# A fused audio block: the linear term of L1 attention in one bf16 product a head, and attention pieces gathered at seven places a stage

**Profiler page.** How to read it: one execution, slowest core, us unless ns; L and a number is a source line. 1 busy time by engine, 2 the same in 40 slices (tenths; PEclk the granted TensorE clock), 3 DMA queues, 4 the chain that set the end, 5 groups by cost and what they waited for, 6 DMA issues and landing times.

```text
span 629.1 us, 21769 instructions
## 1 busy us (share of the span) xinstructions
PE 618.5 (98%) x9757; PEld 365.1 (58%) x9757; DVE 556.0 (88%) x1073; ACT 536.4 (85%) x805; POOL 19.9 (3%) x26
## 2 busy tenths in 40 slices
PE   7999999999999999999999999999999999999997
PEld 7655655655556555655556555665566555664553
DVE  6989899999997799989997899998997799889653
ACT  3999969987999689977999689968999599986672
POOL 2010001000100000000100000001000000001000
PEclk9999999999999999999999999999999999999999
DMA  6000000000000000000000000000000000000001
GB/s 229 3 3 2 2 3 2 2 2 3 2 3 1 2 3 3 3 2 3 2 3 2 2 3 2 2 2 3 2 2 2 2 3 3 2 2 3 1 2 34
DMA packets 3644, 5.50 MB, mean 9 GB/s; under 512 B 2400, under 2 KB 2912, under 8 KB 3424
## 3 DMA queue, kind: packets, MB, share of 16 engines
q1 hardware_dynamic: 2832, 2.72, 1.4%
q10 hardware_dynamic: 720, 1.41, 0.7%
HBM read 3.60 MB, written 0.52 MB: 7 GB/s over the span
## 4 chain that ended last, share of the span: by engine, by line
PE 89%; DVE 8%; DMA 2%; issue 1%; ACT 0%; ACTq 0%; POOL 0%; DVEq 0%
PE ps L1215 65%; PE ps L1255 5%; DVE D L372 5%; PE ps L1243 3%; PE ps L1185 3%; PE ps L1193 3%; DMA const<-cols 2%; PE ps L1235 1%; PE ps L1205 1%; PE ps L1361 1%; PE ps L1311 1%; PE ps L1325 1%; PE ps L1375 1%; PE ps L1198 1%; PE ps L1176 1%
## 5 line engine op out<-in xcount | busy, mean ns | idle before, releaser
L1215 PE MATMUL ps<-D,hot 128*32 128x256 f32 x8064 | 455.0, 380 | 1.4 <-DVE D L372 1.0
L1215 PEld LDWEIGHTS ps<-D,hot 128*32 128x32 f32 x8064 | 252.2, 110 | 187.0 <-issue 23.7
L371 ACT ACTIVATE D<-qn,neg_x 128x1024 f32<-128x1024 f32 x211 | 224.0, 1145 | 10.8 <-PE ps L1215 10.5
L371 ACT ACTIVATE D<-xc,neg_x 128x1024 f32<-128x1024 f32 x202 | 215.4, 1152 | 16.6 <-PE ps L1215 16.4
L372 DVE TENSOR_SCALAR D<-xc,neg_x 128x1024 f32<-128x1024 f32 x310 | 209.7, 750 | 1.8 <-PE ps L1215 1.2
L372 DVE TENSOR_SCALAR D<-qn,neg_x 128x1024 f32<-128x1024 f32 x301 | 203.4, 750 | 2.0 <-PE ps L1215 1.6
L432 ACT ACTIVATE A<-ps,neg_xw 128x128 f32<-128x128 f32 x128 | 44.9, 366 | 6.7 <-PE ps L1235 5.4
L821 DVE TENSOR_TENSOR V<-ps,row 128x512 f32<-128x512 f32 x32 | 20.6, 686 | 9.3 <-PE ps L1193 9.2
L432 ACT ACTIVATION_READ_ACCUMULATOR A<-ps,neg_xw 128x1 f32 x128 | 26.6, 208 | 0.0
L1255 PE MATMUL ps<-AT,V 128*64 128x128 f32 x256 | 26.4, 285 | 0.0
L780 DVE TENSOR_SCALAR xc<-ps,const,inv_wk 128x256 f32<-128x256 f32 x32 | 15.2, 538 | 11.9 <-PE ps L1185 6.0
(11 more groups left out here) (182 smaller groups left out, 332.4 us busy)
## 6 DMA issues: line engine op xcount, KB each, us to landing
const<-cols SPq DMA_DIRECT2D x1, 1099.0 KB, 11.3
const<-cols ACTq DMA_DIRECT2D x1, 640.0 KB, 9.8
xc<-x_t SPq DMA_DIRECT2D x1, 520.0 KB, 7.8
row<-rows ACTq DMA_DIRECT2D x1, 512.0 KB, 11.6
out<-D SPq DMA_DIRECT2D x4, 128.0 KB, 2.0
xc<-x_t SPq DMA_DIRECT2D x2, 130.0 KB, 2.6
xc<-x_t SPq DMA_DIRECT2D x1, 260.0 KB, 5.7
row<-rows ACTq DMA_DIRECT2D x1, 149.0 KB, 5.9
```

Source lines behind the costliest of these rows:

```text
L371: return nc.scalar.activation(dst, qn[S % 2][:, :, b, :], ACT.Relu, bias=minus_x)
L1215: ins = nc.tensor.matmul(R(S)[32 * g:32 * g + 32, hd, :], hot[:, hd, at:at + 32], D[:, n % SLOTS, g, hd * GC:(hd + 1) * GC], start=False, ...
```

**Old kernel.**

| | before |
|---|---|
| time, median of 3 | 631.13 us |
| profiled execution | 631.03 us, span 629.1 us |
| TensorE (PE) busy | 618.5 us, 98% |
| VectorE (DVE) busy | 556.0 us, 88% |
| ScalarE (ACT) busy | 536.4 us, 85% |
| GpSimd (POOL) busy | 19.9 us, 3% |
| granted TensorE clock | 1.00 |
| distances (L1215), PE busy | 455.0 us |

**Task.**

```python
# v = x @ wqv_w.T + wqv_b -> q, vf, vb [b, tok, 8, 64];   k = x[:, :, None, :] * wk
# a[b, s, t, h] = -sum_w |q[b, s, h, w] - k[b, t, h, w]| / sqrt(64)
a = jnp.concatenate([a, jnp.zeros((b, 1, t, h), a.dtype)], axis=1)
a = jax.nn.softmax(a, axis=1)[:, :t]
bf = jnp.einsum('bsdh,bshw->bdhw', a, vf)
bb = jnp.einsum('bdsh,bshw->bdhw', a, vb)
o = (bf + bb).sum(axis=2).reshape(b, t, d)
y = o * jax.nn.sigmoid(1.702 * o)
return x + (y @ fanin_w.T + fanin_b)
```

**Patch.** The row of each head is now formed three times in `row_w` (three groups of 8 partitions in each block of 32). ScalarE makes a bf16 copy `lin_hi` beside `lin_row`; three VectorE instructions (`split_rows`) turn the three copies into the exact bf16 parts of the value, `lin3`; and `linear_part` of stages 1 to 7 is a bf16 product with `spread3`, whose 32 rows a head hold three ones. Stage 0 keeps the float32 product. In program order, TensorE's transpositions, mixes and projections between sets move: they stood behind eleven sets of a stage (2, 4 to 13) and now stand behind six (4, 7, 8, 10, 11, 13), with the linear part the seventh place. Stage 6 keeps its `linear_rows` behind set 12, and stage 7, without projections for a next stage, goes from ten places to six. Some VectorE work moves too.

```diff
@@ build
+        row_hot3 = sb("row_hot3", [P, NH])
+        spread3 = sb("spread3", [P, NH, P], BF16)
+        lin_hi = sb("lin_hi", [P, GC], BF16)
+        lin3 = sb("lin3", [P, GC], BF16)
@@ act_pieces
-            four = ... else k in ((14,) if S == 1 else (4, 9, 14))
+            four = ... else k in ((14,) if S == 1 else (0, 9, 14))
@@ gpsimd
+            pool.wait_ge(row_hot_ready, 1)
+            nc.gpsimd.tensor_copy(spread3[:], row_hot3[:].unsqueeze(2).to_broadcast([P, NH, P])).then_inc(spread3_ready, 1)
@@ scalar, save_rows
+                if G > 1:
+                    act.wait_ge(lin3_ready, G - 1)
+                if G:
+                    nc.scalar.activation(lin_hi[:], ps[:, bank, 0:GC], ACT.Copy).then_inc(hi_ready, 1)
@@ vector
+            def split_rows(G):
+
+                dve.wait_ge(hi_ready, G)
+                dve.wait_ge(row_ready, G + 1)
+                step(nc.vector.scalar_tensor_tensor(out=lin_row[:], in0=lin_hi[:], scalar=cst("less_hi"), in1=lin_row[:],
+                                                    op0=ALU.mult, op1=ALU.add))
+                step(nc.vector.tensor_copy(lin_hi[:], lin_row[:]))
+                nc.vector.scalar_tensor_tensor(out=lin3[:], in0=lin_hi[:], scalar=cst("less_mid"), in1=lin_row[:],
+                                               op0=ALU.mult, op1=ALU.add).then_inc(lin3_ready, 1)
...
+            nc.vector.tensor_reduce(row_hot3[:], ident.rearrange("p (r q n) -> p n r q", r=TQ, n=NH)[:, :, :, 0:3], AX.XY,
+                                    ALU.add)
...
@@ vector, stage 0
+                        if k == 12:
+                            affine(2, 0)
                         if k == 14:
                             conv_variance(2)
+                            affine(2, 1)
+                            affine(2, 2)
                         if k == 15:
                             save_q(1, 1, 6)
+                            split_rows(1)
@@ vector, later stages
-                        if k == 14:
+                        if k == (14 if S + 1 == NG else 15):
                             save_v(S, 1, (side(S, 1), side(S, 2)), 0)
                         if k == 15:
+                            if S + 1 < NG:
+                                split_rows(S + 1)
                             save_v(S, 0, (side(S, 0), side(S, 3)), 1)
@@ vector, stage 1
                         if k == 0:
-                            affine(2, 0)
-                            affine(2, 1)
-                            affine(2, 2)
-                        if k == 1:
                             prelu(2, 0)
                             prelu(2, 1)
+                        if k == 1:
                             norm_stats(2)
                             norm_aggregate(2)
@@ vector, tail
             router_weights(2)
+            router_parts(2)
             weigh(7)
             finish(0)
-            router_parts(2)
@@ tensor, linear_part
+                if G:
+                    pe.wait_ge(spread3_ready, 1)
+                    pe.wait_ge(lin3_ready, G)
+                hot_rows, terms = (spread3, lin3) if G else (spread, lin_row)
-                        nc.tensor.matmul(R(G)[:, 2 * r + odd, :], spread[rows, 2 * r + odd, :], lin_row[rows, :],
+                        nc.tensor.matmul(R(G)[:, 2 * r + odd, :], hot_rows[rows, 2 * r + odd, :], terms[rows, :],
@@ tensor, stages 1 to 7
-                        if k in (2, 4, 6, 8):
-                            transpose_a(S - 1, k // 2 - 1)
-                        if k in (5, 7, 9, 11):
-                            mix(S - 1, (k - 5) // 2)
+                        for j in {4: (0, 1), 7: (2,)}.get(k, ()):
+                            transpose_a(S - 1, j)
+                        for j in {7: (0, 1), 11: (2, 3)}.get(k, ()):
+                            mix(S - 1, j)
+                        if k == 7:
+                            pe.wait_ge(e_ready, 4 * S)
+                            if S in (1, 2, 4):
+                                transpose_x(S // 2 + 2)
...
+                        if k == 8:
...
+                            transpose_a(S - 1, 3)
...
-                            if k == 12:
+                            if k == 13:
                                 pe.wait_ge(q_ready, 2 * (S + 1) + 4)
                                 project_v(S, 1, (side(S, 1), side(S, 2)))
```

More of the change, by code:

```diff
@@ L41 @@
 COLS = {}
-for _k, _names in enumerate(([("conv_w", TAPS), ("conv_c", 1), ("gamma_c", 1), ("beta_c", 1), ("alpha_c", 1), ("wk", NH), ("bq", NH),
+for _k, _names in enumerate(([("conv_w", TAPS), ("conv_c", 1), ("gamma_c", 1), ("beta_c", 1), ("alpha_c", 1), ("less_hi", 1), ("less_mid", 1), ("wk", NH), ("bq", NH),
                 ("ident", P), ("wq", 4 * 2 * C),
@@ L244, in build @@
         row_psum, row_ready, spread_ready = sem("row_psum"), sem("row_ready"), sem("spread_ready")
+        hi_ready, lin3_ready, spread3_ready = sem("hi_ready"), sem("lin3_ready"), sem("spread3_ready")
         qp_ready, q_ready = sem("qp_ready"), sem("q_ready")
@@ L271, in act_pieces @@
         def act_pieces(S, k):
-            four = k in (1, 2, 4, 5, 7, 8, 10, 11, 13, 14) if S == 0 else k in ((14,) if S == 1 else (4, 9, 14))
+            four = k in (1, 2, 4, 5, 7, 8, 10, 11, 13, 14) if S == 0 else k in ((14,) if S == 1 else (0, 9, 14))
             return ((0, 1), (1, 1), (2, 1), (3, 1)) if four else ((0, 1), (2, 1), (3, 1))
@@ L967, in _ @@
                 rows = slice(C * i, C * i + C)
-                ins = nc.vector.tensor_copy(row_w[rows, :, 4 * i:4 * i + 4],
-                                            sum_q[rows, :].unsqueeze(1).to_broadcast([C, TQ, 4]))
+                ins = nc.vector.tensor_copy(
+                    row_w[rows, :, 0:3 * NH].rearrange("p r (q n) -> p r q n", n=NH)[:, :, :, 4 * i:4 * i + 4],
+                    sum_q[rows, :].unsqueeze(1).unsqueeze(1).to_broadcast([C, TQ, 3, 4]))
             ins.then_inc(sums_ready, 1)
@@ L1446, in _ @@
                     else:
-                        if k in (2, 4, 6, 8):
-                            transpose_a(S - 1, k // 2 - 1)
-                        if k in (5, 7, 9, 11):
-                            mix(S - 1, (k - 5) // 2)
+                        for j in {4: (0, 1), 7: (2,)}.get(k, ()):
[6 more added lines that the diff above has]
+                                transpose_x(S // 2 + 2)
+                            if S == 5:
+                                project_y(0)
+                            if S == 6:
+                                transpose_x2(0)
+                            if S == 7:
+                                router_second(0)
+                        if k == 8:
+                            if S in (1, 2, 4):
+                                pe.wait_ge(neg_x_ready[S // 2 + 2], 2)
+                            if S == 5:
+                                pe.wait_ge(h_ready[0], 1)
+                            if S == 6:
+                                pe.wait_ge(x2t_ready[0], 1)
+                            if S == 7:
+                                pe.wait_ge(logit_read[0], 1)
+                            transpose_a(S - 1, 3)
                         if S + 1 < NG:
@@ L1473, in _ @@
                             project_v(S, 0, (side(S, 0), side(S, 3)))
[L1474 to L1479, removed]
                     if S in (2, 4, 6) and k == 11:
                         weigh_x(S // 2 + 1)
[L1482 to L1487, removed]
-                    if S == 6:
[L1489 to L1493, removed]
+                    if S == 6:
                         if k == 10:
@@ L1497, in _ @@
                     if S == 7:
[L1498 to L1502, removed]
                         if k == 8:
@@ L1601, in _pack @@
     put("swap", slice(0, P), np.roll(np.eye(P, dtype=dt), C, axis=1))
+    part_of = (np.arange(P) % 32 // NH).reshape(P, 1)
+    put("less_hi", slice(0, P), -(part_of >= 1).astype(dt))
+    put("less_mid", slice(0, P), -(part_of >= 2).astype(dt))
     for i in range(BG):
```

**After the run.** Change in run time: +1.2%.

The changed kernel takes 638.57 us (median of 4 runs, 637.88 to 642.34) against 631.09 us before: ratio 1.0118, 95% interval 1.0091 to 1.0144. It is slower by 1.2%, where 620.3 us was forecast.

What follows compares the result with a forecast made beforehand. The prediction took TensorE, busy 98% of the span, to bound all eight stages. From 631.1 us it took 13.1 us of TensorE work and added 2.3 us for waits and the opening: 620.3 us, range 617.5 to 625.

Steps and rivals of the forecast that it cites:

- TensorE's work: TensorE, stages 1 to 7: 33 fewer places, 8.2 us, and bf16 linear parts, 4.9 us; about 13 us less together.
- small waits of TensorE for pieces, 0.2 to 0.3 us a stage: Inside the stages: TensorE waits a little for pieces, more in stages 1 and 5; 2 us together.
- the near tie: Stage 5: VectorE, with three more instructions (about 1.3 us), needs 68.7 us where TensorE would need about 69.2.
- the two stages in which the forecast looked for more: Stages 1 and 5: TensorE's waits for pieces exceed 0.2 to 0.3 us, within 2 us for all stages.
- should not show: Ahead of each stage: the wait for the split rows stays hidden, since VectorE ran about 5 us ahead there.
- The other side: Next stage's first sets: VectorE late, 1.3 us more work, TensorE waits 2 us or more; about 633 us; slower: chance 0.03.
- The product's gain: Linear part of seven stages: bf16 takes 0.4 us instead of 1.08, saving 0.7 us each, 4.9 us.

**Why the prediction was wrong.**

The forecast was 620.3 us, with a range of 617.5 to 625; measured were 638.57 us, 1.2% above the 631.09 us of before.

**TensorE's work: right.** The forecast took 0.25 us for each change away from the small distance matmuls and back, and 0.7 us for each linear part in bf16, 13.1 us in all. Stage 3, the one with no new waits between its sets, went from 69.30 to 67.30 us: 0.75 us of linear part (1.08 to 0.33 us) and 1.25 us for five places. The Trainium skill, "TensorEngine Tiling (Array Packing)", section Key Properties, says that a change of tiling mode drains the engine. The trace agrees in kind: a set ahead of another shape takes 3.59 us, and two sets in a row 7.04.

**The step that failed: "small waits of TensorE for pieces, 0.2 to 0.3 us a stage", 2 us together.** Those were some 20 us: 13.5 us of gain were due at the prices above, and the stages of the profiled kernel came out 6.9 us longer instead. The forecast compared VectorE's busy time in stage 5 (68.7 us) with what TensorE would need (69.2 us). Its window of 71.00 us was longer than the stage of 70.20, in which VectorE was busy 66.65 us, so the pair is 68.0 against 68.4: the near tie stands. What failed is that work and slack were taken to move freely inside a stage. They do not: three slots of `D` let an engine run at most three sets ahead, and the order of each engine is fixed.

**The main cause: inputs that come too late for consumers in a fixed order.** Transpositions, projections and logits now come later in TensorE's order or behind longer groups, and the split waits for rows that TensorE forms late in stage 0. The copies and splits that hang on them have fixed places in the order of ScalarE and VectorE. Those two stop, lose their lead, and TensorE then waits for them. Half of it is the new order: with that alone, float32 linear parts and all, the kernel took 634.28 us, and its stages were 1.8 us longer than before where 8.25 us of gain were due, 10.1 us lost. With the bf16 product and its split alone, in the old order, 6.3 us were lost against what was due, 5.0 in stage 1 and 1.2 in stage 5 (the two stages in which the forecast looked for more, within its 2 us). The last 4.0 us come only with both together, in stages 2, 4, 5 and 6. The same 20 us, told by place and by what mending each gave:

- **5.6 us: ScalarE's copy of the third transposed piece.** With x (or its second form) transposed behind the mixes of set 7, ScalarE stood for it (2.64 us in stage 2), formed set 9's four pieces, and only then copied the piece that frees the bank for the q projection, where TensorE stood (2.09 us). Copying it one set earlier took 1.15, 1.60, 1.58 and 1.23 us off stages 1, 2, 4 and 6, and nothing off 3 and 5.
- **5.0 us: the split behind stage 0.** The forecast said that the wait for split rows "should not show", since VectorE ran 5 us ahead. TensorE did not wait for the rows. VectorE did: 3.1 us for ScalarE's copy of them, and ScalarE had itself stood 5.46 us for TensorE, which forms these rows at 84.95 us, one set ahead of the linear part at 89.17. (In stage 2 it forms them four sets ahead, and no such wait shows.) VectorE was then late with the first sets of stage 1. With stage 1's linear part in float32 and no such split, stage 1 was 4.28 us shorter in spite of 0.74 us more of product.
- **3.6 us: the logits of stage 7.** Behind a transposition and two mixes, they kept VectorE for 3.3 us; it was late for set 15, and TensorE waited 2.05 us. The granted clock was 1.00 up to there and 0.50, the 1.2 GHz level, in the 3.4 us behind the wait, in which 48 matmuls took 4.41 us and not 2.72. With the logits ahead of the mixes the wait was 0.15 us, the clock stayed at 1.00, and the part from stage 7 on was 3.6 us shorter. The Trainium skill, "TensorE: Matmul & The Clock Gate", section What's actually happening, describes just two levels, full and half, with the low one after idling; the trace agrees on the levels (1.00 and 0.50), but not every wait brought the low one, since the 2.09 us in stage 2 did not.
- **About 7 us in stages 2, 4, 5 and, less, 6, of which VectorE's pace is shown for 3.2.** With the first three mended, stages 2, 4 and 5 still took 71.07, 71.07 and 70.32 us, no better than before. Leaving out two of the split's three instructions took 0.85, 0.83 and 0.87 us off them, as much as the two last, 0.67 us off stage 6, and 0.01 us off stage 3. Two waits of 0.5 us for ScalarE's pieces, in stages 2 and 4, stayed. A likely reading, not shown by a run of its own: TensorE's breaks between sets 2 to 7 used to give VectorE time, and now that time comes in lumps behind sets 7 and 8, when VectorE's slots are full.

These sum to 21.2 us. Some 1 us of it the old kernel had lost too: with these mended, and a float32 linear part as before, stage 1 beats the old one by 2.09 us, while its five places account for 1.25.

**The other side was named, with half the cause.** The forecast's strongest way to a loss, VectorE late at every stage for its bunched v copies and split, at 633 us, had 3% for any slower outcome and missed ScalarE and the clock. Lateness did not come at every stage: it was worst at stage 1, and absent at stage 3.

**The product's gain is only a gain where TensorE sets the pace.** In the old order, the bf16 linear part alone shortened stages 2, 3, 4 and 6 by 0.73 to 0.74 us, but stage 1 was 4.29 us longer and the kernel took 632.14 us, no different from before within the interval (ratio 1.0013, 0.9999 to 1.0028). In the new order, stages 2 and 4 were longer with the split (72.70, 72.68 us) than without (72.02 both): 1.25 us more of VectorE against 0.75 us less of TensorE.

**What stays open.** How the rest of the 7 us, beyond the 3.2, divides between the lumps, the later v copy, and the fourth ScalarE piece that moved from set 4 to set 0 was not measured. With the first three mended the kernel took 625.12 us, 0.9899 of before (0.9863 to 0.9934): about half of the 13.5 us that were due.

**What to carry to other kernels.**

When work of the busiest engine is gathered into fewer, later lumps, list what each piece feeds, and where its consumer stands in its own fixed order; a consumer that used to find its input ready will stop, and all behind it is late. Price slack set by set against the depth of the buffers, not by the busy share of a stage: here VectorE, busy 95% of stage 5 in the kernel before, was relieved of 0.85 us of work in the changed one, and the stage got shorter by 0.87. And put a new instruction that waits for another engine where that engine is known to be past it, since its wait costs as well as its work (here 3.1 us of standing and 1.25 us of work came back as 5.0). Follow such a wait to its end: VectorE stood for ScalarE, but ScalarE stood for TensorE.

**What the runs showed of the hardware.**

In the kernel after, TensorE's wait of 2.05 us at the end of stage 7 was followed by 3.4 us at a granted clock of 0.50. The profiled executions of the three others that had this wait show the same 48 matmuls slow (4.2 to 4.4 us and not 2.7); in those of the four without it, the one before included, the clock there stayed at 1.00. Putting the logits ahead took away 1.90 us of wait and with it 1.69 us of slow matmuls, 3.6 us together. It does not come in every execution: of the 23 executions of the four kernels with the wait, 21 had a mean granted clock of 0.994 to 0.997, and two, of the kernel with the early third copy, had 1.00 and took 3.6 us less than its profiled one (which also had the longer opening). Of the kernels without the wait, one execution of that with the shorter split had 0.997 as well, and no trace of it shows where. A wait of 2.09 us in stage 2 had no such effect: the clock was 1.00 all through that stage. The one at the end of stage 7 came with more pauses around it (4.19 us busy in the 6.00 us up to 581.0 us of the span, most of the wait among them).

In some executions the opening is longer by 2 to 3 us: the first linear part starts at 17.2 to 17.4 us of the span in five profiled executions and at 19.2 to 20.1 in three, so two medians of such runs can differ by more than a change does, where the start-to-start times of stages that an edit left alone agree within 0.03 us from kernel to kernel.
